# A bias row as two rounded parts, two products at other places and no filler product, in an adaLN, linear attention and expert block on eight cores

## Chip, cores and metric

The kernel runs on the 8 cores of one Trainium2 chip. Each core computes one batch of 256 tokens; no data pass between cores. The metric is the device time of the slowest core in microseconds (us). TensorE (PE in the rows), VectorE (DVE), ScalarE (ACT) and GpSimd (POOL) each work through a program of their own and wait for each other on semaphores; DMAs are issued by SyncE (SP) and by ScalarE.

## What is computed

Modulation, a layer norm, 12 attention layers without softmax, a second layer norm, and 8 experts of which each token uses two:

```python
mod = silu(c) @ wmod                       # sa, ca, ga, sb, cb, gb: one row of 128 per batch
h = layernorm(x) * (1 + ca) + sa           # x: 256 tokens x 128 channels per core
for i in range(12):                        # 16 heads of 8 channels
    q, k, v = split(h @ Wqkv[i].T + bqkv[i])
    y = (q @ k.T / sqrt(8)) @ v            # per head, no softmax
    h = y @ Wproj[i].T + bproj[i] + h
x = x + gated(ga) * h
h = layernorm(x) * (1 + cb) + sb
gate = softmax(h @ Wg.T); keep the two largest, divided by their sum
out = sum over e of gate[e] * ((a_e * sigmoid(b_e)) @ Wo.T + bo)   # a_e, b_e = split(h @ W1[e].T + b1[e])
x = x + gated(gb) * out
```

## The kernel before

Without a softmax the attention layers are linear in the tokens for given keys and values, so the kernel does not carry the tokens through the layers. It keeps 128 x 128 matrices: `t`, which maps the normalised tokens `w` to the state of the layer, and `u`, the Gram matrix of the tokens (with their sum) times `t`. All of it is fp32, 128 x 128 a product; every TensorE product goes through the helper `mm` (L336), so the rows tell products apart by their operands.

Ahead of the layers (L347 to L387 of TensorE's program): eight filler products of ones with ones (`keep_warm`, L348) run until the modulation's `silu_bc` is there. Two products give `one_ca` and `sa_mean` (`mod_bank`). One more filler follows (L355, `UNTIL_W = 1`), then a product of ones with `bkv_rows`, which spreads the second layer's key and value biases (one row of 256) over all 128 partitions of `rows_bank` (L357); ScalarE copies it to `bkv_sb[:, 1]` (L634). Then come the token products: the sum over tokens (`ones_g_bank`, two products, the first wants `w`'s first half from VectorE, the second `w`'s second half from ScalarE, L631) and the Gram matrix. VectorE makes `u0_shift` and `u0_t` from them, TensorE the first `k`, `q`, `gv`, `gq`, and `t0_t` and `u0_t` go through `ident` into `t_bank` and `u_bank`, where the layers add to them.

A layer on TensorE, in the order in which the code stands: `m` from `k` and `gv` (masked to heads by VectorE), `q` and `gq`, the first halves of the next `k` and `gv`, `s` and `gs` from `m`, `weights_ahead` (projection weights of one layer times key and value weights of the next, for two layers on, copied by ScalarE to `w_ahead`), the second halves of `k` and `gv`, the additions to `t` and `u`, and `lost_bias` (L395, one column: what the projection's bias adds to a query bias; ScalarE makes `bq_left` of it, L652). `lost_bias` stands once in a layer and twice in layer 0. VectorE copies `k`, `gv`, `t`, `u`, `m`, `q`, `gq` out of the banks, ScalarE `s`, `gs` and `w_ahead`, POOL prepares bias tiles (`gv_bias`, `gq_bias`, `u_bias`).

After the layers: the gains and the projection give `a` (`a_bank`, copied by ScalarE, L699), products of `w_t` with `a` give the attention's output, VectorE and ScalarE normalise it, `rstd_diag` products turn it, and VectorE makes the rounded `h_hi` and the rest `h_lo` (L930, L936). The experts take three fp32r products of 512 columns per expert and half of the tokens (`hidden_high`, `hidden_low`); a fourth, `bias(n)`, adds the bias `b1` of an expert from its rounded parts `b1_parts` into one of 8 banks (L399). `bias(0)` to `bias(5)` stand among the products that lead to `h_hi`.

ScalarE's queue begins with three DMAs (`c_mod_sb`, `bcol_sb`, `bkv_rows`), then the load of the sigmoid's table, two sigmoids and `silu_bc`. Nothing but this written order and the semaphores sets what runs when.

Of the kernel before, what the change touches and what calls it, by code (L numbers as in the profile page):

```python
# [7 lines left out]
P = 128  # L8
# [12 lines left out]
WARM_UP, UNTIL_W = 8, 1  # L21
# [3 lines left out]
def adaln_attention_moe(nc, x, c_mod, w_layer, b_kv, b_cols, wmod_rest, wg_t, w1_t, b1_sel, wo_t, bo_row, consts, out):  # L25
# [18 lines left out]
    BY_ACT = (8, 9, 10, 11, 13)  # L44

    with ExitStack() as ctx:
# [50 lines left out]
        bkv_sb, bkv_rows = sb("bkv_sb", [P, L, 2 * P]), sb("bkv_rows", [P, 4 * P])  # L97
        bcol_sb = sb("bcol_sb", [P, 2, L])
# [53 lines left out]
        names = """rows_cleared rows_mm bkv_first_ready wp_in x_in c_mod_in wmod_in bcol_in bkv_rows_in bkv_second_in bkv_third_in bkv_in b1_sel_in b1_cols_in b1_wide_in small_in  # L152
# [62 lines left out]
        def _(pool):  # L215
# [21 lines left out]

            nc.gpsimd.memset(head_fill[:], float(HEAD) ** -0.5).then_inc(S["mask_step"], 1)
# [7 lines left out]
            def bias_tiles(layer):  # L246
# [9 lines left out]
                if 1 < layer < LAST:  # L256
                    pool.wait_ge(S["bq_ready"], 2 * layer)
                    nc.gpsimd.tensor_scalar(gq_bias[:, layer, :], ones_g[:], bq_left[:, layer:layer + 1], None,  # L258
                                            ALU.mult).then_inc(S["gq_bias_ready"], 1)
# [74 lines left out]
        def _(pe):  # L334
# [20 lines left out]
            keep_warm(q_bank, UNTIL_W)  # L355
            pe.wait_ge(S["bkv_rows_in"], 16)
            mm(rows_bank[:, BOTH], ones[:], bkv_rows[:, 2 * P:4 * P]).then_inc(S["rows_mm"], 1)  # L357
# [28 lines left out]
            pe.wait_ge(S["bkv_first_ready"], 1)  # L386
            mm(u_bank[:, FIRST], ident[:], u0_t[:], stop=False)  # L387
# [21 lines left out]
            for layer in range(L):  # L409
# [44 lines left out]
                if layer + 2 <= LAST:  # L454
                    if layer == 0:
                        pe.wait_ge(S["ahead_ready"], 1)
                    else:
                        pe.wait_ge(S["bq_ready"], 2 * (layer + 1))
# [16 lines left out]
                if layer < LAST:  # L475
# [37 lines left out]
            pe.wait_ge(S["sel_ready"], 1)  # L513
            pe.wait_ge(S["b1_ready"], 1)
# [97 lines left out]
        def _(act):  # L612
# [3 lines left out]
            act.dma_start(bkv_rows[0:1, :], b_kv[0:2].rearrange("(o l) c -> o (l c)", o=1)).then_inc(S["bkv_rows_in"], 16)  # L616

# [15 lines left out]
            act.wait_ge(S["rows_mm"], 1)  # L633
            nc.scalar.activation(bkv_sb[:, 1, :], rows_bank[:, BOTH], ACT.Copy).then_inc(S["bkv_first_ready"], 1)  # L634
# [7 lines left out]
            nc.scalar.activation(beta_mean[:], beta[:], ACT.Copy, scale=1.0 / P).then_inc(S["beta_mean_ready"], 1)  # L642

# [5 lines left out]
            def copy_lost(layer):  # L649

                act.wait_ge(S["lost_done"], max(layer, 2))
# [11 lines left out]
            for layer in range(L):  # L663
# [21 lines left out]
                if layer == 0:  # L685
                    copy_lost(1)
# [6 lines left out]
                if layer + 2 <= LAST:  # L693
# [48 lines left out]
        def _(dve):  # L742
# [116 lines left out]
            nc.vector.tensor_copy(k[:], k_bank[:, FIRST]).then_inc(S["k_ready"], 1)  # L859
            dve.wait_ge(S["gv_done"], 1)  # L860
# [9 lines left out]
            for layer in range(L):  # L870
# [13 lines left out]
                elif layer < LAST:  # L884
# [6 lines left out]
                    if layer == 1:  # L891
                        copy_gq(bq_left[:, 1:2])
                    else:
                        dve.wait_ge(S["gq_bias_ready"], layer - 1)
# [189 lines left out]
```

## Time and profile before

| what | us |
|---|---|
| median of 3 runs (lowest, highest) | 71.60 (71.40, 71.64) |
| the profiled execution | 71.31 |
| its span, slowest core | 69.5 |
| its spans, all cores | 68.6 to 69.5 |
| TensorE busy | 65.7 (95%) |
| VectorE, ScalarE, POOL busy | 42.0, 37.3, 43.1 |

The span runs from the first to the last instruction of the slowest core; the execution's own time has 1.8 us more. A matmul's row gives its start and the time to its end, and matmuls overlap in the array, so how long TensorE is held by a product is read from one start to the next. An fp32 product stands as two instructions in the rows. The granted clock is 1.00 as a mean over each core; which of the two levels (1.2 and 2.4 GHz) a stretch has shows in the distance of equal products. In a row, the bracket is the engine's idle time before it and what ended that.

### The profile page before, as it was taken

The numbers are of one execution on the slowest core, as the hardware profiler recorded it, in microseconds if no ns is written. First come the engines' busy times: TensorE is split into PE (matmuls) and PEld (weight loads), VectorE is DVE, ScalarE is ACT, GpSimd is POOL, SyncE is SP. The second block draws the span as 40 slices with busy tenths as digits, with TensorE's granted clock in tenths as the row PEclk, the third lists the DMA queues.
The fourth block names the chain that finished last, engine by engine and source line by source line (L and its number), as shares of the span: only waits on it lengthen the run. The fifth ranks groups of instructions, "written<-read, shape, count | busy, mean of one in ns | idle before, by whom it ended". The sixth has DMA issues, their size and how long they took to land.

```text
span 69.5 us, 1486 instructions; the slowest of 8 cores (68.6 to 69.5 us)
## 1 busy us (share of the span) xinstructions
PE 65.7 (95%) x459; PEld 60.6 (87%) x459; DVE 42.0 (60%) x162; ACT 37.3 (54%) x119; POOL 43.1 (62%) x79
## 2 busy tenths in 40 slices
PE   3999999999999999999999999999999999999940
PEld 3998999999999999999999999888778787879930
DVE  0074454537282828685766858760795999878260
ACT  0653416344425252868695944794951799847400
POOL 6437080386966395999999997407007939997000
DMA  0897998999999989999730000000000000000002
GB/s 0 211 167 172 323 278 206 251 283 361 389 249 320 300 289 347 276 219 202 224 112 17 0 0 0 0 9 0 0 0 0 5 0 0 0 0 0 9 0 75
DMA packets 5002, 9.20 MB, mean 132 GB/s; under 512 B 1393, under 2 KB 2417, under 8 KB 4738
## 3 DMA queue, kind: packets, MB, share of 16 engines
q1 hardware_dynamic: 4560, 8.89, 45.3%
q10 hardware_dynamic: 434, 0.21, 1.0%
q8 instruction: 4, 0.07, 0.4%
q14 instruction: 4, 0.03, 0.2%
HBM read 8.97 MB, written 0.13 MB: 131 GB/s over the span
## 4 chain that ended last, share of the span: by engine, by line
PE 93%; DVE 2%; issue 1%; POOL 0%; DVEq 0%; POOLq 0%
PE bank L336 92%; PE bank L339 2%; DVE out_sb L1035 1%; DVE base L1029 1%; POOL ones L216 0%; DVEq L1027 0%; POOLq L1077 0%
## 5 line engine op out<-in xcount | busy, mean ns | idle before, releaser
L254 POOL TENSOR_SCALAR gv_bias<-bkv_sb,g_col 128x128 f32<-128x128 f32 x11 | 6.6, 602 | 4.5 <-ACT g_col L638 2.2
L781 DVE SCALAR_TENSOR_TENSOR k<-bkv_sb,bank 128x128 f32<-128x128 f32 x11 | 3.2, 288 | 10.2 <-PE bank L336 10.2
L258 POOL TENSOR_SCALAR gq_bias<-ones_g,bq_left 128x128 f32<-128x128 f32 x9 | 5.4, 602 | 4.8 <-ACT bq_left_mean L654 4.8
L675 ACT ACTIVATE s<-bank 128x128 f32<-128x128 f32 x12 | 3.3, 277 | 9.0 <-PE bank L336 8.9
L261 POOL TENSOR_SCALAR u_bias<-ones_g,beta 128x128 f32<-128x128 f32 x10 | 7.7, 768 | 0.0
L336 PE MATMUL bank<-w_sb,tu 128*128 128x128 f32 x44 | 6.9, 275 | 0.0
L953 DVE SCALAR_TENSOR_TENSOR gm<-bank,kept,sig 128x256 f32<-128x256 f32 x14 | 6.3, 478 | 0.8 <-ACT sig L713 0.8
L336 PE MATMUL bank<-tu,w_sb 128*128 128x128 f32 x42 | 6.7, 277 | 0.0
L336 PE MATMUL bank<-w_sb 128*128 128x256 f32 x22 | 6.6, 381 | 0.0
L713 ACT ACTIVATE sig<-bank 128x256 f32<-128x256 f32 x14 | 5.1, 382 | 2.0 <-PE bank L336 1.9
L646 ACT ACTIVATE w_ahead<-bank 128x256 f32<-128x256 f32 x11 | 4.2, 384 | 3.6 <-PE bank L336 3.6
L336 PEld LDWEIGHTS bank<-w_sb,tu 128*128 128x128 f32 x44 | 6.0, 192 | 0.1
L336 PEld LDWEIGHTS bank<-tu,w_sb 128*128 128x128 f32 x42 | 5.6, 192 | 0.1
L330 POOL TENSOR_TENSOR acc<-acc,gm 128x256 f32<-128x256 f32 x8 | 5.7, 753 | 0.0
L336 PE MATMUL bank<-w_hi,h_hi 128*128 128x512 f32 x14 | 5.6, 401 | 0.0
L336 PE MATMUL bank<-w_lo,h_hi 128*128 128x512 f32 x14 | 5.6, 398 | 0.0
L336 PE MATMUL bank<-gv,k 128*128 128x128 f32 x24 | 5.5, 310 | 0.0
L336 PE MATMUL bank<-w_hi,h_lo 128*128 128x512 f32 x14 | 5.4, 400 | 0.0
L336 PE MATMUL bank<-ones 128*128 128x128 f32 x18 | 4.4, 430 | 1.0 <-POOL ones L216 1.0
L875 DVE TENSOR_TENSOR m<-bank,head_mask 128x128 f32<-128x128 f32 x12 | 3.5, 292 | 2.8 <-PE bank L336 2.8
L652 ACT ACTIVATE bq_left<-bank,bcol_sb 128x1 f32<-128x1 f32 x11 | 2.9, 261 | 4.3 <-PE bank L336 3.9
L291 POOL TENSOR_TENSOR w_lo<-w_sb,w_hi 128x512 fp32r<-128x512 f32 x4 | 5.1, 1269 | 0.0
(208 smaller groups left out, 190.1 us busy)
## 6 DMA issues: line engine op xcount, KB each, us to landing
w_sb<-w_layer SPq DMA_DIRECT2D x11, 320.0 KB, 12.2
w_sb<-w_t SPq DMA_DIRECT2D x2, 1024.0 KB, 18.6
bkv_sb<-b_kv SPq DMA_DIRECT2D x2, 512.0 KB, 12.2
b_wide<-b_sel SPq DMA_DIRECT2D x1, 768.0 KB, 12.0
bkv_sb<-b_kv SPq DMA_DIRECT2D x1, 256.0 KB, 8.9
wmod_sb<-wmod_rest SPq DMA_DIRECT2D x1, 256.0 KB, 20.8
w_sb<-w_layer SPq DMA_DIRECT2D x1, 192.0 KB, 3.2
c_mod_sb<-c_mod ACTq DMA_DIRECT2D x1, 128.5 KB, 3.0
```

Source lines behind the costliest of these rows:

```text
L254: nc.gpsimd.tensor_scalar(gv_bias[:, layer, :], bkv_sb[:, layer, SECOND], g_col[:], None, ALU.mult).then_inc(S["gv_bias_ready"], 1)
L258: nc.gpsimd.tensor_scalar(gq_bias[:, layer, :], ones_g[:], bq_left[:, layer:layer + 1], None, ALU.mult).then_inc(S["gq_bias_ready"], 1)
L261: nc.gpsimd.tensor_scalar(u_bias[:, layer, :], ones_g[:], beta[:, layer:layer + 1], None, ALU.mult).then_inc(S["u_bias_ready"], 1)
L291: nc.gpsimd.tensor_tensor(w1_lo[:, e, :], w1_sb[:, e, :], f32(w1_hi[:, e, :]), ALU.subtract).then_inc(S["low_by_pool"], 1)
L330: nc.gpsimd.tensor_tensor(acc[:, t], before, gm[:, e, t], ALU.add).then_inc(S["acc_step"], 1)
L336: return nc.tensor.matmul(dst, lhs_t, rhs, start=start, stop=stop, skip_group_check=True)
L646: nc.scalar.activation(w_ahead[:, layer % AHEAD, :], spare_bank[:, BOTH], ACT.Copy).then_inc(S["ahead_ready"], 1)
L675: nc.scalar.activation(s[:], s_bank[:, FIRST], ACT.Copy).then_inc(S["s_ready"], 1)
L713: nc.scalar.activation(sig[:, n % SLOTS, :], slot(n)[:, H:H1], ACT.Sigmoid).then_inc(S["sig_ready"], 1)
L781: nc.vector.scalar_tensor_tensor(out=k[:], in0=bkv_sb[:, layer, FIRST], scalar=1.0 / P, in1=k_bank[:, FIRST], op0=ALU.mult, op1=ALU.add).t ...
L875: nc.vector.tensor_tensor(m[:], m_bank[:, FIRST], head_mask[:], ALU.mult).then_inc(S["m_ready"], 1)
L953: nc.vector.scalar_tensor_tensor(out=gm[:, e, t, :], in0=slot(n)[:, 0:H], scalar=kept[:, t, e:e + 1], in1=sig[:, n % SLOTS, :], op0=ALU.mu ...
```

## The change

The bias row of layer 1 comes a second time, as a DMA from the host's bias into partition 32 of `bkv_rows` (ScalarE's queue, behind the first). ScalarE rounds both rows to fp32r (`row_hi`), VectorE makes of them the negative rounded row and the negative rest (`row_parts`, rows 0 and 32, the others zero), and one fp32r product with `minus_ones` adds the two up on all partitions. It stands behind `t0_t`'s product; the fp32 product of ones with `bkv_rows` and the filler ahead of it are gone. ScalarE's copy of `rows_bank` moves behind `beta_mean`. `u0_t`'s product into `u_bank`, whose bank the row uses first, moves into layer 0, behind `weights_ahead(2)`. `lost_bias(2)` moves from layer 0 to layer 1; ScalarE's and VectorE's steps on `bq_left(2)` follow, and layer 2's `gq` takes its bias in one VectorE instruction in place of POOL's `gq_bias`. `bias(4)` moves ahead of the products that wait for `a`, and `bias(1)` to its old place between the two `rstd_diag` products.

ScalarE's first instructions, before (its lines are those of the old file; names are the tiles that it writes and reads):

```order
L613 DMA c_mod_sb<-c_mod 128x257
L614 DMA bcol_sb<-b_cols 128x24
L616 DMA bkv_rows<-b_kv 1x512 [waits rows_cleared]
L619 ACT_TABLE_LOAD
L619 ACTIVATE sig_c<-neg_half 128x1 [waits neg_half_built]
```

and with the change:

```order
L618 DMA c_mod_sb<-c_mod 128x257
L619 DMA bcol_sb<-b_cols 128x24
L621 DMA bkv_rows<-b_kv 1x512 [waits rows_cleared]
L622 DMA bkv_rows<-b_kv 1x256
L625 ACT_TABLE_LOAD
L625 ACTIVATE sig_c<-neg_half 128x1 [waits neg_half_built]
```

The second DMA of `bkv_rows` stands ahead of the table load. TensorE between the modulation and the first layer's inputs, before:

```order
L336 MATMUL bank<-silu_bc,c_mod_sb 128x128
L336 MATMUL bank<-ones 128x128
L336 MATMUL bank<-bkv_rows,ones 128x256 [waits bkv_rows_in]
L336 MATMUL bank<-w,ones 128x128 [waits w0_ready,wide_built]
L336 MATMUL bank<-w,ones 128x128 [waits w1_ready]
L336 MATMUL bank<-w 128x129 x2
```

and with the change:

```order
L341 MATMUL bank<-silu_bc,c_mod_sb 128x128
L341 MATMUL bank<-w,ones 128x128 [waits w0_ready,wide_built]
L341 MATMUL bank<-w,ones 128x128 [waits w1_ready]
L341 MATMUL bank<-w 128x129 x2
L341 MATMUL bank<-w_sb,t_t 128x128 [waits w_in0,t0_ready]
```

The token products now follow the modulation directly. TensorE in the second half of layer 0, from `weights_ahead(2)` to `m` of layer 1 (bank<-gv,k), before:

```order
L336 MATMUL bank<-w_sb 128x256 [waits w_in2,ahead_ready]
L336 MATMUL bank<-w_sb,tu 128x128 [waits u_ready]
L336 MATMUL bank<-w_ahead,s 128x128 [waits ahead_ready,s_ready]
L336 MATMUL bank<-w_ahead,gs 128x128 [waits gs_ready]
L336 MATMUL bank<-s,w_sb 128x128
L336 MATMUL bank<-gs,w_sb 128x128
L336 MATMUL bank<-bcol_sb,w_sb 128x1 [waits ahead_ready]
L336 MATMUL bank<-bcol_sb,w_sb 128x1
L336 MATMUL bank<-gv,k 128x128 [waits gv_ready,k_ready]
```

and with the change:

```order
L341 MATMUL bank<-w_sb 128x256 [waits w_in2,ahead_ready]
L341 MATMUL bank<-u_t,ident 128x128 [waits bkv_first_ready]
L341 MATMUL bank<-w_sb,tu 128x128 [waits u_ready]
L341 MATMUL bank<-w_ahead,s 128x128 [waits ahead_ready,s_ready]
L341 MATMUL bank<-w_ahead,gs 128x128 [waits gs_ready]
L341 MATMUL bank<-s,w_sb 128x128
L341 MATMUL bank<-gs,w_sb 128x128
L341 MATMUL bank<-bcol_sb,w_sb 128x1 [waits ahead_ready]
L341 MATMUL bank<-gv,k 128x128 [waits gv_ready,k_ready]
```

`u0_t`'s product has come in, and one of the two columns of `lost_bias` has gone; it stands at the end of layer 1 now. The diff, without the new names of tiles and semaphores:

```diff
+            nc.gpsimd.memset(f32(row_parts[:]), 0.0).then_inc(S["row_parts_built"], 1)
+            nc.gpsimd.memset(f32(minus_ones[:]), -1.0).then_inc(S["row_parts_built"], 1)
             nc.gpsimd.memset(head_fill[:], float(HEAD) ** -0.5).then_inc(S["mask_step"], 1)
...
-                if 1 < layer < LAST:
+                if 2 < layer < LAST:
                     pool.wait_ge(S["bq_ready"], 2 * layer)
...
             mm(mod_bank[:, SECOND], wmod_sa, silu_bc[:]).then_inc(S["mod_mm"], 1)
-            keep_warm(q_bank, UNTIL_W)
-            pe.wait_ge(S["bkv_rows_in"], 16)
-            mm(rows_bank[:, BOTH], ones[:], bkv_rows[:, 2 * P:4 * P]).then_inc(S["rows_mm"], 1)
...
             mm(t_bank[:, FIRST], ident[:], t0_t[:], stop=False)
-            pe.wait_ge(S["bkv_first_ready"], 1)
-            mm(u_bank[:, FIRST], ident[:], u0_t[:], stop=False)
+            pe.wait_ge(S["row_parts_ready"], 1)
+            pe.wait_ge(S["row_parts_built"], 2)
+            mm(rows_bank[:, BOTH], minus_ones[:], row_parts[:]).then_inc(S["rows_mm"], 1)
...
                     weights_ahead(layer + 2)
                 if layer == 0:
+                    pe.wait_ge(S["bkv_first_ready"], 1)
+                    mm(u_bank[:, FIRST], ident[:], u0_t[:], stop=False)
                     pe.wait_ge(S["u_ready"], 1)
                     next_gv()
...
-                        if layer == 0:
-                            lost_bias(1)
-                        lost_bias(layer + 2)
+                        if layer == 1:
+                            lost_bias(2)
+                        lost_bias(layer + 2 if layer > 0 else 1)
                 else:
                     pe.wait_ge(S["wp_wide_ready"], 1)
                     mm(a_bank[:, 0:WIDE], s[:], wp_wide[:], start=False).then_inc(S["a_done"], 1)
+                    pe.wait_ge(S["m_ready"], L)
+                    pe.wait_ge(S["sel_ready"], 1)
+                    pe.wait_ge(S["b1_ready"], 1)
+                    bias(4)
...
                 if t == 0:
-                    bias(4)
-            pe.wait_ge(S["xc1_ready"], NT)
-            bias(1)
+                    bias(1)
...
             act.dma_start(bkv_rows[0:1, :], b_kv[0:2].rearrange("(o l) c -> o (l c)", o=1)).then_inc(S["bkv_rows_in"], 16)
+            act.dma_start(bkv_rows[LOW_ROW:LOW_ROW + 1, 2 * P:4 * P], b_kv[1:2]).then_inc(S["low_row_in"], 16)
...
-            act.wait_ge(S["rows_mm"], 1)
-            nc.scalar.activation(bkv_sb[:, 1, :], rows_bank[:, BOTH], ACT.Copy).then_inc(S["bkv_first_ready"], 1)
+            act.wait_ge(S["bkv_rows_in"], 16)
+            act.wait_ge(S["low_row_in"], 16)
+            nc.scalar.activation(row_hi[:], bkv_rows[0:LOW_ROW + 1, 2 * P:4 * P], ACT.Copy).then_inc(S["row_rounded"], 1)
...
             nc.scalar.activation(beta_mean[:], beta[:], ACT.Copy, scale=1.0 / P).then_inc(S["beta_mean_ready"], 1)
+            act.wait_ge(S["rows_mm"], 1)
+            nc.scalar.activation(bkv_sb[:, 1, :], rows_bank[:, BOTH], ACT.Copy).then_inc(S["bkv_first_ready"], 1)
...
             nc.vector.tensor_copy(k[:], k_bank[:, FIRST]).then_inc(S["k_ready"], 1)
+            dve.wait_ge(S["row_rounded"], 1)
+            dve.wait_ge(S["row_parts_built"], 1)
+            nc.vector.scalar_tensor_tensor(out=row_parts[0:LOW_ROW + 1], in0=f32(row_hi[:]),
+                                           scalar=ident[0:LOW_ROW + 1, LOW_ROW:LOW_ROW + 1],
+                                           in1=bkv_rows[0:LOW_ROW + 1, 2 * P:4 * P], op0=ALU.mult,
+                                           op1=ALU.subtract).then_inc(S["row_parts_ready"], 1)
...
-                    if layer == 1:
-                        copy_gq(bq_left[:, 1:2])
+                    if layer < 3:
+                        copy_gq(bq_left[:, layer:layer + 1])
```

## Rows read from the trace of the kernel before

**Rows 1.** Spans and mean granted clock of two of the cores.
```profile
core 4: 69.5 us, clock 1.000
core 5: 69.3 us, clock 1.000
```

**Rows 2.** Stretch, then busy time and instructions by engine (PE first): core 4's layers.
```profile
9.85:45.35 35.50, 35.47 (x288) 33.94 (x287) 22.53 (x88) 19.69 (x66) 27.02 (x43) 1.00 0.69 202
```

**Rows 3.** Timeline of core 4, TensorE ahead of layer 0: start, us, instruction, count.
```profile
4.62 1.16 PE L336 MATMUL bank<-silu_bc,c_mod_sb 128*128 128x128 f32 x4
5.57 0.63 PE L336 MATMUL bank<-ones 128*128 128x128 f32 x2
6.00 1.06 PE L336 MATMUL bank<-bkv_rows,ones 128*128 128x256 f32 x2
6.85 0.81 PE L336 MATMUL bank<-w,ones 128*128 128x128 f32 x4
7.50 0.61 PE L336 MATMUL bank<-w 128*128 128x129 f32 x4
...
9.63 0.39 PE L336 MATMUL bank<-u_t,ident 128*128 128x128 f32 x2
9.85 0.43 PE L336 MATMUL bank<-gv,k 128*128 128x128 f32 x2
```

**Rows 4.** Timeline of core 5: modulation products, ScalarE's half of the tokens, `m`.
```profile
5.26 0.80 PE L336 MATMUL bank<-silu_bc,c_mod_sb 128*128 128x128 f32 x4 [0.42 <-ACT silu_bc L624]
...
6.28 0.49 ACT L631 ACTIVATE w<-xc,ones,rstd 128x128 f32<-128x128 f32 x1
...
9.59 0.43 PE L336 MATMUL bank<-gv,k 128*128 128x128 f32 x2
```

**Rows 5.** Timeline of core 4, ScalarE ahead of layer 0 (ACTq: its queue's issue).
```profile
1.23 0.45 ACTq L614 DMA_DIRECT2D bcol_sb<-b_cols  x1
1.71 0.53 ACTq L616 DMA_DIRECT2D bkv_rows<-b_kv  x1
2.28 1.28 ACT L619 ACT_TABLE_LOAD   x1 [2.28 <-POOL bkv_rows L218]
...
4.11 0.40 ACT L624 ACTIVATE silu_bc<-c_mod_sb,sig_c 128x128 f32<-128x128 f32 x1
...
5.93 0.50 ACT L631 ACTIVATE w<-xc,ones,rstd 128x128 f32<-128x128 f32 x1
```

**Rows 6.** DMA issues of core 4: size, median us from issue to landing.
```profile
bcol_sb<-b_cols ACTq DMA_DIRECT2D x1, 12.0 KB, 3.3
```

**Rows 7.** Timeline of core 4, VectorE's copies of `gv` for layers 0, 1 and 2.
```profile
9.38 0.29 DVE L861 COPY gv<-bank 128x128 f32<-128x128 f32 x1 [0.50 <-PE bank L336]
...
12.71 0.28 DVE L788 TENSOR_TENSOR gv<-bank,gv_bias 128x128 f32<-128x128 f32 x1
...
16.08 0.28 DVE L788 TENSOR_TENSOR gv<-bank,gv_bias 128x128 f32<-128x128 f32 x1
```

**Rows 8.** Instructions on `b_parts`, core 4: ns (least, median, most), starts, form.
```profile
L336 PE MATMUL bank<-b_parts,sel_r x9: 387/399/481, 49.3 to 60.9; 128*128 128x512 f32 x9
...
L849 DVE SCALAR_TENSOR_TENSOR b_parts<-b_hi,b_sel_sb x1: 774/774/774, 27.4 to 27.4; 16x512 fp32r<-16x512 f32 x1
```

**Rows 9.** Timeline of core 4, TensorE at the ends of layers 0 and 1.
```profile
12.89 0.50 PE L336 MATMUL bank<-bcol_sb,w_sb 128*128 128x1 f32 x4
13.26 0.47 PE L336 MATMUL bank<-gv,k 128*128 128x128 f32 x2
...
16.27 0.28 PE L336 MATMUL bank<-bcol_sb,w_sb 128*128 128x1 f32 x2
16.51 0.46 PE L336 MATMUL bank<-gv,k 128*128 128x128 f32 x2
```

**Rows 10.** Timeline of core 4: ScalarE's copy of `a`, VectorE's first `h_hi`.
```profile
47.87 0.28 ACT L699 ACTIVATE a<-bank 128x130 f32<-128x130 f32 x1 [0.58 <-PE bank L336]
...
50.51 0.41 DVE L930 TENSOR_SCALAR h_hi<-bank,one_cb,mod 128x128 fp32r<-128x128 f32 x1
```

More of the change, by code:

```diff
@@ L19 @@
 MIN_GATE = 0.25
-WARM_UP, UNTIL_W = 8, 1
+WARM_UP = 8
 AHEAD_BY = 3
@@ L44, in adaln_attention_moe @@
     BY_ACT = (8, 9, 10, 11, 13)
+    LOW_ROW = 32
     with ExitStack() as ctx:
@@ L97, in adaln_attention_moe @@
         bkv_sb, bkv_rows = sb("bkv_sb", [P, L, 2 * P]), sb("bkv_rows", [P, 4 * P])
+        row_hi, row_parts = sb("row_hi", [LOW_ROW + 1, 2 * P], F32R), sb("row_parts", [P, 2 * P], F32R)
+        minus_ones = sb("minus_ones", [P, P], F32R)
         bcol_sb = sb("bcol_sb", [P, 2, L])
@@ L150, in adaln_attention_moe @@
         base, out_sb = sb("base", [P, NT, P]), sb("out_sb", [P, NT, P])
-        names = """rows_cleared rows_mm bkv_first_ready wp_in x_in c_mod_in wmod_in bcol_in bkv_rows_in bkv_second_in bkv_third_in bkv_in b1_sel_in b1_cols_in b1_wide_in small_in
+        names = """rows_cleared row_parts_built row_rounded row_parts_ready rows_mm bkv_first_ready low_row_in wp_in x_in c_mod_in wmod_in bcol_in bkv_rows_in bkv_second_in bkv_third_in bkv_in b1_sel_in b1_cols_in b1_wide_in small_in
             out_stored ones_built neg_half_built plus_inv_built fills_built shapes_built mask_step mask_built wide_built
@@ L457, in _ @@
                     else:
-                        pe.wait_ge(S["bq_ready"], 2 * (layer + 1))
+                        pe.wait_ge(S["bq_ready"], 2 * (layer + 1) if layer > 1 else 2)
                     weights_ahead(layer + 2)
                 if layer == 0:
+                    pe.wait_ge(S["bkv_first_ready"], 1)
+                    mm(u_bank[:, FIRST], ident[:], u0_t[:], stop=False)
                     pe.wait_ge(S["u_ready"], 1)
@@ L512, in _ @@
                 mm(attn_dve[t][:, 0:WIDE], w_t[:, tokens(t)], a[:], start=False).then_inc(S["attn_done"], 1)
-            pe.wait_ge(S["sel_ready"], 1)
-            pe.wait_ge(S["b1_ready"], 1)
             bias(0)
@@ L649, in copy_lost @@
             def copy_lost(layer):
-                act.wait_ge(S["lost_done"], max(layer, 2))
+                act.wait_ge(S["lost_done"], max(layer, 3) if layer > 1 else 1)
                 nc.scalar.activation(bq_left[:, layer:layer + 1], lost(layer), ACT.Identity, scale=-1.0,
@@ L684, in _ @@
                     nc.scalar.activation(w_t[:], wt_bank[:, BOTH], ACT.Copy).then_inc(S["wt_ready"], 1)
-                if layer == 0:
-                    copy_lost(1)
+                if layer < 2:
+                    copy_lost(layer + 1)
                 if layer == LAST - 2:
@@ L692, in _ @@
                     round_weights(2 * (layer - 5))
-                if layer + 2 <= LAST:
+                if 0 < layer <= LAST - 2:
                     copy_lost(layer + 2)
@@ L890, in _ @@
                     dve.wait_ge(S["gq_done"], layer + 1)
-                    if layer == 1:
-                        copy_gq(bq_left[:, 1:2])
+                    if layer < 3:
+                        copy_gq(bq_left[:, layer:layer + 1])
                     else:
-                        dve.wait_ge(S["gq_bias_ready"], layer - 1)
+                        dve.wait_ge(S["gq_bias_ready"], layer - 2)
                         nc.vector.tensor_tensor(gq[:], gq_bank[:, FIRST], gq_bias[:, layer, :],
```

## Prediction

> **What bounds the kernel now.** I read the core spans first, then TensorE by stretches of core 4, then each engine's timeline ahead of the first layer. Core 4 is the slowest with 69.5 us, core 5 is next to it with 69.3 [rows 1]. The profiled execution took 71.31 us, so 1.8 us lie around the span; the median of the runs shown is 71.60, which is 0.29 above this execution. In the twelve layers TensorE is packed: of the 35.50 us from 9.85 to 45.35 it is busy for 35.47 [rows 2]. So whatever is put in there counts in full unless it falls on one of the short waits. Ahead of the layers it is otherwise. The loop begins with the product `m` of layer 0 (bank<-gv,k): at 9.85 on core 4, at 9.59 on core 5 [rows 3, 4]. From there to the end both need the same, 69.5 - 9.85 = 59.7 and 69.3 - 9.59 = 59.7. The core whose `m` comes last sets the time, and each 0.1 us at `m` is 0.1 us at the end.
>
> What makes `m` late differs from core to core. On core 5 it is data. ScalarE's half of the normalised tokens (`w`, L631) ends at 6.28 + 0.49 = 6.77, and `m` comes 2.82 later [rows 4]; those 2.82 are a chain (sum over tokens, `u0_shift`, `u0_t`, `gv`) that nothing in the change shortens. On core 4 the same half is there at 5.93 + 0.50 = 6.43 [rows 5], but `m` comes 3.42 later, since TensorE is late: the filler starts at 5.57, the bias row's product at 6.00, the token products only at 6.85 [rows 3]. Here TensorE still runs at its lower level (1.2 GHz): the filler takes 6.00 - 5.57 = 0.43, while a product of the same size takes 9.85 - 9.63 = 0.22 at 2.4 GHz [rows 3]. The 0.6 us that core 4 loses against core 5's chain is what the change can win.
>
> **The change, part by part.** *Filler and row product out.* They take 0.43 and 6.85 - 6.00 = 0.85 on core 4 [rows 3]. By this alone the first token product could start right behind the modulation and the second one at 6.43 + 0.1. `m` would come at about 6.43 + 2.82 = 9.25, somewhat later for the lower clock. Core 5 wins nothing, as it waits for its data.
>
> *A second DMA on ScalarE's queue.* The low row of the bias is a DMA of its own, issued by ScalarE ahead of its table load. These issues hold ScalarE up: `bkv_rows` is issued at 1.71 for 0.53, and the table load starts at 2.28, the issue before it started at 1.23 [rows 5]. So one more moves the table load by 0.48 (the distance of the two issues) to 0.57 (from the issue of `bkv_rows` to the load); I take 0.57, as the new one writes the same tile from one row too. It is no less than zero, since nothing leaves the queue. Behind it on ScalarE stand the load (1.28), both sigmoids, `silu_bc` (ends 4.51) and, past the modulation products, `w` at 5.93 [rows 5]. On core 4 `silu_bc` already sets the modulation: it ends at 4.51, and the products start at 4.62 [rows 3, 5]. So the whole chain shifts, and `w` ends at 6.43 + 0.57 = 7.00 in place of 6.43. Then `m` comes at 7.00 + 2.82 = 9.82, or up to 0.1 later as the clock rises only at about 7.3 (two products take 7.50 - 6.85 = 0.65 there, one of each level [rows 3]). Before it was 9.85. **The work taken off TensorE is given back as a wait for ScalarE: between -0.03 and +0.07 on core 4, I take 0.** On core 5 the load is followed by a wait for the modulation data (TensorE stands idle for 0.42 until `silu_bc` comes [rows 4]), so there the issue is hidden and `m` stays at 9.59.
>
> *Rounding, parts, copies.* ScalarE's `row_hi` waits for both DMAs. Behind it stand the copies of `ones_g` and `g_col`, and so all of `gv`. The queue's other small DMA took 3.3 us from issue to landing [rows 6]; an issue at 2.28 lands at 5.6, well ahead of 7.00. VectorE's `row_parts` stands between the copies of `k` and `gv`, where VectorE idles for 0.50 until TensorE delivers [rows 7]. The nearest row, the same operation on 16 x 512, takes 0.77 [rows 8]; half the columns are about 0.4, which fits, and the bound above is 0.77 - 0.50 = 0.27 late. POOL's two fills go into its idle time, ahead of a mask that is wanted only behind `m`. The product itself has one fp32r pass: 512 columns take 0.40 from start to end [rows 8], so 256 fit into the 0.22 that `u0_t`'s product leaves. I take 0 for all of these.
>
> *`u0_t`'s product goes into layer 0.* At 9.63 it was hidden: `gv` is copied at 9.38 + 0.29 = 9.67 [rows 7], and `m` starts some 0.15 behind such a copy (16.08 + 0.28 = 16.36, `m` at 16.51 [rows 7, 9]), so not before 9.82. In layer 0 it stands between two products that follow each other without a pause, and costs 0.22 there. For it the product `lost(2)` leaves the end of layer 0. The two start at 12.89, `m` of layer 1 follows at 13.26, so each takes 0.18 [rows 9]; but `gv` is copied at 12.71 + 0.28 = 12.99 [rows 7], so `m` could not start before 13.14, and only 0.12 is won. Layer 0: +0.10. In layer 1 `lost(2)` joins `lost(3)`, which starts at 16.27 [rows 9]. Two of them end at 16.27 + 0.37 = 16.64 against 16.51, so +0.13. Together **+0.23 on every core**; the least is 0.10 (only one of the two tails is full), the most 0.22 + 0.18 = 0.40.
>
> *The two bias products at the other end.* `bias(4)` goes to where TensorE waits for `a`, which ScalarE copies from 47.87 to 48.15 [rows 10]. `bias(1)` moves within a stretch that waits for VectorE, since the first expert product needs `h_hi`, ready at 50.51 + 0.41 = 50.92 [rows 10]. It was hidden before and stays so. 0, at the most 0.05 either way.
>
> **The sum.** Core 4: 0 + 0.23 + 0 = +0.23; core 5: 0 + 0.23 = +0.23, still behind core 4. Against its own execution 71.31 + 0.23 = 71.54. Executions above this one are probably those in which a core's clock rises later still. Before, 1.28 us of filler and row product stand in that stretch; after, less does, so there I take 0.1 off the loss at most. On the median of 71.60 this is 71.74 to 71.83; I say 71.8, a loss at the edge of what a measurement of this kernel can tell from no change (about 0.3%, 0.2 us).
>
> **Rivals.** *The issue costs ScalarE nothing* (it is taken up while the load runs). For it: the trace of before has no fourth issue on this queue. Against it: the load starts 0.04 behind the end of the issue. Then core 4 falls to at most 9.4, core 5 decides with 9.59 + 0.23 = 9.82 against 9.85, and the time is 71.6; where late clocks made the median, 71.4. *The moved products find waits*, and the 0.23 is not paid: 71.5 to 71.6. Against it speaks the packed stretch. *The clock stays down*, the one on the far side: much slower. After the change an early core pauses twice before its clock has risen: from the end of the fillers at 4.62 to the modulation at 4.62 + 0.57, and from the end of the first token product (5.19 + 0.86 + 0.43 = 6.48) to 7.1. If the clock then stays at 1.2 GHz as far as `m`, eight products (one over tokens, two of the Gram matrix, five of layer 0's inputs) take 0.43 in place of 0.22: 8 x 0.21 = 1.7, of which the chain's own waits hide some 0.3. That gives 71.6 + 0.23 + 1.4 = 73.2. It decides only on a core whose clock has not risen by about 6.5; core 4 would be such, core 5 not. Against it: on core 5 the clock rose during the modulation products (four passes in 0.80, against 1.16 on core 4) in spite of a pause of 0.42 [rows 3, 4]. The Trainium skill ("TensorE: Matmul & The Clock Gate", section "Part 1: The HAM clock gate (the "warmup" mystery)") says that "the default state is throttled, and activity releases the throttle", so by it pauses in the warm-up can only hurt; core 5's row agrees only so far that one pause was not enough.
>
> **How the numbers follow.** Forecast 0.50 (71.65 to 71.95, half of it over 71.81); issue free 0.18 (71.4 to 71.65); moved products free 0.10 (71.5 to 71.65); clock stays down 0.17 (72.7 to 73.3); the rest 0.05. Faster by over 0.3% (under 71.39): 0.07 + 0.03 = 0.10. Slower (over 71.81): 0.25 + 0.17 + 0.03 = 0.45. Within: 0.45. Range 71.4 to 72.1: it leaves out the clock case and the far ends of the others.
>
> **What would show it.** The table load near 2.85 and `w` ending near 7.0 on the cores whose modulation data come early; TensorE idle ahead of the second token product; `m` of layer 0 at 9.8 on core 4's like and unchanged on core 5's; from `m` to `m` 3.51 in layer 0 and 3.38 in layer 1, against 13.26 - 9.85 = 3.41 and 16.51 - 13.26 = 3.25; the same rest after them. A table load that has not moved, or layers as long as before, would prove me wrong towards faster; token products at 0.43 apiece beyond 7.5 towards much slower.

## The result and the profile after

The changed kernel takes 72.38 us (median of 4, 72.15 to 72.48), the kernel before 71.50 in the same session: a ratio of 1.0138 (95%: 1.0088 to 1.0188). The profiled execution took 72.48 us, 1.17 more than the one before (71.31). Forecast were 71.8 and a range up to 72.1.

The spans of the cores (compare [rows 1]) show at once where the time is:

```profile
core 0: 69.1 us, clock 1.000
core 1: 70.7 us, clock 1.000
core 2: 69.0 us, clock 1.000
core 3: 68.6 us, clock 1.000
```

Seven cores are between 68.6 and 69.4, no slower than before. One is at 70.7, and each of the four executions has such a core (1, 2, 1 and 6; 7 as well in the second). Ratios here and below compare executions within 1.5% of a kernel's fastest, so where most executions are without such a core the ratio mostly leaves out those with one, and two executions in which a whole die was at 74.9 us or more are in no count. TensorE's timeline of that core 1, ahead of layer 0 (it answers to [rows 3]):

```profile
4.90 1.22 PE L341 MATMUL bank<-silu_bc,c_mod_sb 128*128 128x128 f32 x4
6.16 1.46 PE L341 MATMUL bank<-w,ones 128*128 128x128 f32 x4
7.41 1.07 PE L341 MATMUL bank<-w 128*128 128x129 f32 x4
8.27 0.63 PE L341 MATMUL bank<-w_sb,t_t 128*128 128x128 f32 x2
8.70 0.64 PE L341 MATMUL bank<-bkv_rows,plus_inv 128*128 128x128 f32 x2
...
9.98 0.57 PE L341 MATMUL bank<-bkv_rows,ones_g 128*128 128x128 f32 x2
10.39 0.39 PE L341 MATMUL bank<-u_t,w_sb 128*128 128x128 f32 x2
10.61 0.39 PE L341 MATMUL bank<-t_t,ident 128*128 128x128 f32 x2
...
11.03 0.46 PE L341 MATMUL bank<-gv,k 128*128 128x128 f32 x2
```

and of core 0, whose modulation starts 0.05 earlier:

```profile
4.85 1.22 PE L341 MATMUL bank<-silu_bc,c_mod_sb 128*128 128x128 f32 x4
5.98 1.28 PE L341 MATMUL bank<-w,ones 128*128 128x128 f32 x4
7.10 0.61 PE L341 MATMUL bank<-w 128*128 128x129 f32 x4
...
9.42 0.46 PE L341 MATMUL bank<-gv,k 128*128 128x128 f32 x2
```

On core 1 the products follow each other at 0.43 (8.27, 8.70) up to 10.39 and at 0.22 from there (10.39, 10.61): the clock stays at 1.2 GHz until the product for `gq`. On core 0 it rises at about 7. (Its wait behind the first token product is too short for a bracket; from start to start it is about 0.2.) `m` of layer 0 comes at 11.03 and at 9.42; the latest one before was at 9.85 [rows 3]. From `m` to the end it is 59.6 as before, so 11.03 - 9.85 = 1.18 is the whole loss.

ScalarE on core 0, for [rows 5]:

```profile
1.73 0.53 ACTq L621 DMA_DIRECT2D bkv_rows<-b_kv  x1
2.29 0.24 ACTq L622 DMA_DIRECT2D bkv_rows<-b_kv  x1
2.56 1.28 ACT L625 ACT_TABLE_LOAD   x1 [2.56 <-issue]
...
4.39 0.40 ACT L630 ACTIVATE silu_bc<-c_mod_sb,sig_c 128x128 f32<-128x128 f32 x1
...
6.22 0.49 ACT L637 ACTIVATE w<-xc,ones,rstd 128x128 f32<-128x128 f32 x1
```

The second DMA's issue takes 0.24, not 0.53, and moves table load and `silu_bc` by 0.28. TensorE at the ends of layers 0 and 1 on core 0, for [rows 9]:

```profile
11.38 0.39 PE L341 MATMUL bank<-u_t,ident 128*128 128x128 f32 x2
...
12.72 0.28 PE L341 MATMUL bank<-bcol_sb,w_sb 128*128 128x1 f32 x2
12.96 0.46 PE L341 MATMUL bank<-gv,k 128*128 128x128 f32 x2
...
15.96 0.50 PE L341 MATMUL bank<-bcol_sb,w_sb 128*128 128x1 f32 x4
16.32 0.47 PE L341 MATMUL bank<-gv,k 128*128 128x128 f32 x2
```

Layer 0 takes 12.96 - 9.42 = 3.54 and layer 1 3.36. On cores 5 and 6, which begin early, layer 0 takes 4.38 and 3.87, as TensorE pauses ahead of a product that on core 5 waits for weights (last section).

### The profile page after: what moved, and what is told of

Its sections match the earlier page's. It is cut to its first block, busy times and chain, and to the rows that moved or that the text cites. A ratio compares the mean times of both kernels' runs of the same rounds, so it can differ in the third digit from the quotient of the medians.

```text
span 70.7 us, 1486 instructions; the slowest of 8 cores (68.6 to 70.7 us)
## 1 busy us (share of the span) xinstructions
PE 66.9 (95%) x456; PEld 61.4 (87%) x456; DVE 43.6 (62%) x163; ACT 37.6 (53%) x120; POOL 42.7 (60%) x80
## 4 chain that ended last, share of the span: by engine, by line
PE 88%; ACT 3%; ACTq 2%; DVE 2%; issue 1%; DVEq 0%
PE bank L341 87%; ACT L625 2%; PE bank L344 2%; DVE out_sb L1051 1%; ACTq L621 1%; ACTq L619 1%; ACT silu_bc L630 1%; ACTq L618 1%; DVE base L1045 1%; ACTq L622 0%; ACT sig_c L628 0%; ACT sig_c L625 0%; DVEq L1043 0%; ACTq L627 0%
## 5 line engine op out<-in xcount | busy, mean ns | idle before, releaser
L263 POOL TENSOR_SCALAR gq_bias<-ones_g,bq_left 128x128 f32<-128x128 f32 x8 | 4.8, 601 | 6.2 <-ACT bq_left_mean L663 6.2
L668 ACT ACTIVATE w_hi<-w_sb 128x512 fp32r<-128x512 f32 x8 | 5.0, 625 | 0.0
```

Source lines behind the costliest of these rows:

```text
L668: nc.scalar.activation(w1_hi[:, e, :], w1_sb[:, e, :], ACT.Copy).then_inc(S["w1_rounded"], 1)
```

## The experiments

A core with a span of 70.0 us or more is called late here. In the profiled executions its first product at 2.4 GHz comes at 9.9 to 10.7, on all other cores at 3.9 to 7.4; none lies between. All runs, counted:

| kernel | executions | with a late core | late cores | ratio to before (95%) |
|---|---|---|---|---|
| before, the experiments' sessions | 127 | 4 | 4 of 1016 | 1 |
| changed, both runs | 9 | 8 | 16 of 72 | 1.0138 (1.0088 to 1.0188), first run |
| e1, filler back | 13 | 1 | 1 of 104 | 1.0001 (0.9986 to 1.0016) |
| e2, before without filler | 12 | 2 | 2 of 96 | 0.9979 (0.9960 to 0.9998) |
| e3, no second DMA | 12 | 7 | 12 of 96 | 0.9982 (0.9949 to 1.0015) |
| e4, `u0_t` at its old place | 5 | 5 | 7 of 40 | 1.0183 (1.0157 to 1.0210) |
| f1, filler and `u0_t` back | 12 | 1 | 2 of 96 | 0.9979 (0.9957 to 1.0002) |
| f2, and `lost_bias(2)` back | 11 | 1 | 2 of 88 | 0.9989 (0.9968 to 1.0009) |
| f3, before with the DMA issue | 12 | 1 | 1 of 96 | 1.0017 (0.9995 to 1.0039) |
| f4, filler between token products | 12 | 7 | 10 of 96 | 1.0003 (0.9975 to 1.0030) |
| g1, filler taken from ahead | 6 | 6 | 12 of 48 | 1.0140 (1.0090 to 1.0190) |
| g2, nine fillers ahead | 12 | 1 | 1 of 96 | 0.9995 (0.9970 to 1.0019) |
| g4, one row | 12 | 4 | 4 of 96 | 1.0030 (1.0001 to 1.0059) |
| h1, f1 with early fills | 12 | 2 | 2 of 96 | 0.9978 (0.9950 to 1.0006) |
| h2, only early fills | 5 | 5 | 8 of 40 | 1.0159 (1.0131 to 1.0186) |
| h3, h1 with one row | 13 | 4 | 4 of 104 | 0.9973 (0.9952 to 0.9994) |
| i1, h1 with nine fillers | 12 | 0 | 0 of 96 | 0.9988 (0.9971 to 1.0005) |

**The changed kernel again**, in the session of g1 and g2.

> The changed kernel as it is, on the same chip as the others: how often a core is late, for comparison with their counts. By the four executions so far (5 late cores of 32, one at least in each): 12 to 18% of the cores, a late core in three executions of four or more, 72.2 to 72.5.

Median 72.33, late cores in 4 of 5 executions, 11 cores of 40 (28%, more than the 12 to 18% expected). The one execution without took 71.04, the kernel before 71.05: where no core was late, the change cost nothing.

**e1: the filler back.**

```diff
             mm(mod_bank[:, SECOND], wmod_sa, silu_bc[:]).then_inc(S["mod_mm"], 1)
+            keep_warm(q_bank, 1)
```

> The changed kernel with one filler product back behind the modulation; nothing else is undone. Two theories of the late core (its clock rises at 10.36 and its m of layer 0 starts at 11.03, in place of 9.0 to 9.4 on the others). Theory W: between 4.8 and 7 us TensorE has too little to do, because the filler and the row's product (1.28 us at the lower level) are gone. Then 0.43 of them back is enough on most cores: no core above 70.0 us, m of layer 0 at 9.6 at the latest, 71.0 to 71.5 us. Theory P: it is the new pause of 0.02 to 0.07 between the fillers and the modulation, which the second DMA on ScalarE's queue makes. That pause stays, so in most executions one core is still at 70.4 to 70.7 and the time is 72.1 to 72.5.

71.10, one late core of 104, as theory W has it. This run differs from the changed kernel by the filler alone, so the late cores come from what TensorE does ahead of the layers. That one core shows a pause ahead of the modulation, from its late `c`:

```profile
5.08 1.22 PE L341 MATMUL bank<-silu_bc,c_mod_sb 128*128 128x128 f32 x4 [0.26 <-ACT silu_bc L631]
6.10 0.63 PE L341 MATMUL bank<-ones 128*128 128x128 f32 x2
6.74 1.19 PE L341 MATMUL bank<-w,ones 128*128 128x128 f32 x4
```

**e2: the kernel before without its filler.**

```diff
-            keep_warm(q_bank, UNTIL_W)
```

> The kernel before without its one filler product behind the modulation; the row's fp32 product stays where it was. Theory W: a third of the work is gone (0.43 of 1.28 us), so late cores are possible but rarer than in the changed kernel: at most one execution in three with a core above 70.0, median 71.1 to 71.6; on cores with early data m of layer 0 comes up to 0.43 earlier than 9.85. Theory P: no second DMA, no pause ahead of the modulation, so never a late core, 71.1 to 71.5. If a core is above 70.0 in every execution (72.1 to 72.5), the one filler alone kept the clock.

70.99; late cores in 2 of 12 executions. The filler alone did not hold the clock. That the row's product behind it fills most of the same stretch is the likely reason; on the late core of this run's profile `c` was late, and the modulation starts at 5.36, 0.53 behind the fillers.

**e3: no second DMA.**

```diff
-            act.dma_start(bkv_rows[LOW_ROW:LOW_ROW + 1, 2 * P:4 * P], b_kv[1:2]).then_inc(S["low_row_in"], 16)
...
-            act.wait_ge(S["low_row_in"], 16)
```

> The changed kernel without the second DMA of the bias row; the low part of that row is left out of the result, all instructions behind it stay. The table load should start 0.27 earlier (2.29 in place of 2.56), silu_bc end at 4.51 in place of 4.79 and the modulation follow the fillers at 4.62 with no pause where c arrives early. Theory W: as much work is missing as in the changed kernel, so one core is still above 70.0 in most executions: 72.0 to 72.5. Theory P: no late core, and the 0.27 are won besides: 70.9 to 71.2.

12 late cores of 96 and a median of 72.22. The pause that the DMA makes ahead of the modulation is not needed for late cores; theory P falls. That it adds some is not excluded: 12 of 96 is less than 16 of 72.

**f3: the issue alone**, in the kernel before.

```diff
+            act.dma_start(low_row[32:33, :], b_kv[1:2]).then_inc(S["low_row_in"], 16)
```

> The kernel before with one more small DMA on ScalarE's queue ahead of the table load (the bias row into a tile that nothing reads). What the issue costs alone: by the prediction 0.57, then silu_bc ends at 5.08 in place of 4.51 on cores with early data and, since filler and row product follow without a pause there, m of layer 0 comes 0.4 to 0.5 later than 9.85: 71.4 to 71.6 us. By the trace of the changed kernel 0.27: 71.1 to 71.3. Theory W (too little work raises the clock late): no work is missing, so no core above 70.0. Theory P (the pause ahead of the modulation): a core above 70.0 in most executions, 72.2 or more.

71.17 against 71.02, one late core. Core 4:

```profile
2.29 0.24 ACTq L619 DMA_DIRECT2D low_row<-b_kv  x1
2.56 1.28 ACT L622 ACT_TABLE_LOAD   x1 [2.56 <-issue]
...
4.39 0.40 ACT L627 ACTIVATE silu_bc<-c_mod_sb,sig_c 128x128 f32<-128x128 f32 x1
```

So the issue delays by 0.28 again, and P falls from the other side too.

**f4: the same filler, between the token products.**

```diff
+            keep_warm(q_bank, 1)
             pe.wait_ge(S["w1_ready"], 1)
```

> The changed kernel with the filler product not behind the modulation but between the two token products, where TensorE waits for ScalarE's half of the tokens. Theory W (the amount of work counts, not which of the pauses it fills): late cores as rare as with the filler behind the modulation, at most one execution in ten, 71.0 to 71.3 us. If the pause between modulation and first token product is the one that counts, a core above 70.0 in most executions, 72.1 to 72.5.

10 late cores of 96, against 1 of 104 with the same filler behind the modulation: the amount of work alone does not decide, and theory W falls in this form. The pause behind the modulation stays, and the filler comes only behind the first token product. None of this run's late cores stands in its profile, so that this is the reason is argued from g1 and g2, not shown here.

**g1 and g2: where the filler stands.** In g1 one filler is moved from ahead of the modulation to behind it; in g2 there is one more ahead and none behind. g1:

```diff
-WARM_UP = 8
+WARM_UP = 7
...
+            keep_warm(q_bank, 1)
```

> The changed kernel with one of its eight fillers ahead of the modulation taken from there and put behind the modulation: as much work as in the changed kernel, at another place. Pause ahead of the modulation 0.43 longer (the fillers end at 4.19 in place of 4.62), pause behind it shorter by 0.43 on a core at the lower level. Theory S (what counts is the sum of TensorE's pauses between 4.6 and 7): the sum stays, so late cores as in the changed kernel, in most executions, 72.1 to 72.6. Theory B (the pause right behind the modulation counts): as rare as with the filler added behind it, at most one execution in ten, 71.0 to 71.2.

12 late cores of 48 (25%, 22% in the changed kernel): as theory S has it, and B falls, since the pause behind the modulation was filled. Two cores of this run show one thing more, first core 6, then core 0:

```profile
4.83 1.22 PE L341 MATMUL bank<-silu_bc,c_mod_sb 128*128 128x128 f32 x4 [0.42 <-ACT silu_bc L631]
5.84 0.64 PE L341 MATMUL bank<-ones 128*128 128x128 f32 x2
6.27 1.28 PE L341 MATMUL bank<-w,ones 128*128 128x128 f32 x4
7.34 1.07 PE L341 MATMUL bank<-w 128*128 128x129 f32 x4
```
```profile
4.83 1.22 PE L341 MATMUL bank<-silu_bc,c_mod_sb 128*128 128x128 f32 x4 [0.42 <-ACT silu_bc L631]
5.84 0.63 PE L341 MATMUL bank<-ones 128*128 128x128 f32 x2
6.27 0.97 PE L341 MATMUL bank<-w,ones 128*128 128x128 f32 x4
7.08 0.61 PE L341 MATMUL bank<-w 128*128 128x129 f32 x4
```

Up to 6.27 they agree to 0.01, and behind it core 6 pauses some 0.15 longer; core 0 is at 2.4 GHz by 7.08, core 6 not before 10.7. The likely reading is that each core has a moment of its own, and that the pauses set on how many it is missed; what that moment hangs on is not shown. g2:

```diff
-WARM_UP = 8
+WARM_UP = 9
```

> The changed kernel with nine fillers ahead of the modulation in place of eight, and none behind. On a core at the lower level they end at 5.05 and not 4.62, so where c arrives early the modulation starts at 5.05 in place of 4.85 to 4.90 and the pause behind it shrinks by about 0.2. Theory S: all of the pause ahead of the modulation is filled (0.2 to 0.3), late cores rare, at most one execution in five: 71.1 to 71.3, of which up to 0.2 is the later modulation. Theory B: 0.1 to 0.3 of pause stays behind the modulation, late cores in at least half of the executions, 72.2 or more as a median.

71.10, one late core of 96, with no filler behind the modulation: S again.

How far does S go? It was tested by counts of late cores; core by core it can be read from the starts of TensorE's instructions, as what lies between two of them beyond the 0.21 that a pass of 128 columns takes at 1.2 GHz (an estimate from the traces of all profiled executions). Between 3.5 and 7.0, or the rise if it came earlier, the twelve late cores lost 0.90 to 1.36 us by this, core 1 of the changed kernel 1.09. The 55 cores that rose between 6.4 and 7.4 lost 0.06 to 1.32: 42 of them less than any late core, 13 as much as one; the other 77 had risen by 6.1. So long pauses go with late cores, but which of the cores that pause is late stays open. Idle brackets and busy shares don't show it: by busy time core 1 worked for 2.19 of the 2.30 us from 4.6 to 6.9, since a product's modelled end covers short pauses behind it.

**h2: POOL's two fills ahead of `rstd`, nothing else.** In the changed kernel VectorE's `w` is stretched. First VectorE and POOL on core 0 of the changed kernel, then VectorE on core 4 of the kernel before:

```profile
5.38 0.45 DVE L766 TENSOR_SCALAR w<-xc,rstd 128x128 f32<-128x128 f32 x1 [0.61 <-POOL rstd L234]
...
5.30 0.31 POOL L241 MEMSET row_parts<- 128x256 f32 x1
```
```profile
5.53 0.29 DVE L757 TENSOR_SCALAR w<-xc,rstd 128x128 f32<-128x128 f32 x1 [0.61 <-POOL rstd L231]
```

```diff
+            nc.gpsimd.memset(f32(row_parts[:]), 0.0).then_inc(S["row_parts_built"], 1)
+            nc.gpsimd.memset(f32(minus_ones[:]), -1.0).then_inc(S["row_parts_built"], 1)
             pool.wait_ge(S["neg_half_built"], 1)
             pool.wait_ge(S["eps_done"], 1)
```

> The changed kernel with nothing but the two fills moved ahead of rstd. By theory F the first token product can start up to 0.16 earlier on a core whose modulation is done by then, so the pause behind the modulation shrinks by up to 0.16. By theory S (the sum of TensorE's pauses between 4.6 and 7) late cores then become rarer, but not rare, as the filler removed 0.43 and this only 0.16: from some 25% of the cores to 5 to 15%, still one in most executions, 71.5 to 72.4. If late cores are as rare as with the filler, the fills were the main cause; if as frequent as before, the 0.16 doesn't count.

`w` is back at 0.29, but 8 of 40 cores are late, about as many as in the changed kernel and more than the 5 to 15% that S had here. Late core 2 shows the likely reason:

```profile
5.85 0.75 PE L341 MATMUL bank<-w,ones 128*128 128x128 f32 x2
6.76 0.80 PE L341 MATMUL bank<-w,ones 128*128 128x128 f32 x2 [0.16 <-ACT w L637]
```

The first token product follows the modulation directly, and TensorE waits for ScalarE's half instead. The pause moved; the sum, 1.02 by the starts, hardly shrank.

**e4 and f2: the layers.** `u0_t`'s product ahead of `m` again, the row's product behind it in another half of the bank:

```diff
             mm(t_bank[:, FIRST], ident[:], t0_t[:], stop=False)
+            mm(u_bank[:, FIRST], ident[:], u0_t[:], stop=False)
...
                 mm(m_bank[:, FIRST], k[:], gv[:]).then_inc(S["m_done"], 1)
+                if layer == 0:
+                    mm(rows_bank[:, BOTH], minus_ones[:], row_parts[:]).then_inc(S["rows_mm"], 1)
```

> The changed kernel with u0_t's product back ahead of m of layer 0 and the row's fp32r product right behind that m, in another half of the bank. From m to m layer 0 should fall from 3.54 by u0_t's 0.22 and rise by the row's one pass, 0.11, so 3.43 (the step that costs u0_t's product at its full 0.22 in layer 0). If a wait of layer 0 hid part of u0_t's product, layer 0 stays at 3.5 or more. The clock: as in the changed kernel by theory W and by theory P, one core above 70.0 in most executions, so 72.2 to 72.4 in time.

Layer 0 falls from 3.54 to 3.41, by 0.13, which is 0.22 less the row's pass of about 0.1. On core 1:

```profile
9.49 0.43 PE L342 MATMUL bank<-gv,k 128*128 128x128 f32 x2
9.68 0.37 PE L342 MATMUL bank<-row_parts,minus_ones 128*128 128x256 f32 x1
9.88 0.59 PE L342 MATMUL bank<-w_sb 128*128 128x256 f32 x2
...
12.90 0.35 PE L342 MATMUL bank<-gv,k 128*128 128x128 f32 x1
```

The time doesn't show it, since late cores set it.

> The changed kernel with both repairs: one filler product back behind the modulation, and u0_t's product back ahead of m of layer 0 with the row's product behind that m. If the two repairs add up: a late core in at most one execution in ten (the filler alone: 1 of 104 cores), layers 0 to 3 of 3.41, 3.36, 3.20 and 3.20, so 0.13 less than with the filler alone (71.10): 70.9 to 71.0 us, 0.1 to 0.2% under the kernel before. If the filler's gain hung on what follows it, late cores stay in most executions: 72.2 to 72.4.

70.86 against 71.02. In the trace the two repairs add up: layers 0 to 3 take 13.17, against 13.30 with the filler alone. In the time the gain over the kernel before is not clear of chance, as the interval reaches 1.0002.

f2 undoes `lost_bias(2)` besides:

```diff
-                        if layer == 1:
-                            lost_bias(2)
-                        lost_bias(layer + 2 if layer > 0 else 1)
+                        if layer == 0:
+                            lost_bias(1)
+                        lost_bias(layer + 2)
```

> The run with both repairs, and lost_bias(2) besides back at the end of layer 0, with gq_bias of layer 2 back on POOL. From m to m: layer 1 falls from 3.36 to 3.25 and layer 2 from 3.20 to 3.15. Layer 0 rises from 3.41 by one column product, 0.12 to 0.18. Layer 3 is 3.41 in the kernel before (VectorE pauses 0.19 ahead of a copy of u_bank with nothing to wait for) and 3.20 in the changed one. If that pause comes and goes with the instructions that lost_bias(2) moves, it is back here: 3.41, and the time is 0.1 to 0.2 above the run with both repairs. If it comes from how many instructions stand ahead of it on VectorE (the new row_parts), layer 3 stays at 3.20 and the time is within 0.1.

From `m` to `m`: layer 0 3.53, layer 1 3.25, layer 2 3.15 (3.24 on one core), layer 3 3.20. So the column product is worth 0.12 at the end of layer 0 and 0.11 at that of layer 1, and `gq` of layer 2 in one VectorE instruction costs 0.05. The median is 0.2 above f1's where 0.1 at most was expected, but the two intervals overlap. Layer 3 doesn't come back to 3.41, so VectorE's pause there doesn't hang on what `lost_bias(2)` moves; it seems to go with how many instructions and waits stand ahead of it, and why is open. Before (core 4) and changed (core 0):

```profile
19.45 0.29 DVE L797 TENSOR_TENSOR tu<-bank,beta_mean 128x128 f32<-128x128 f32 x1
...
19.93 0.29 DVE L803 TENSOR_TENSOR tu<-bank,u_bias 128x128 f32<-128x128 f32 x1 [0.19 <-issue]
```
```profile
19.30 0.29 DVE L806 TENSOR_TENSOR tu<-bank,beta_mean 128x128 f32<-128x128 f32 x1
19.53 0.29 DVE L812 TENSOR_TENSOR tu<-bank,u_bias 128x128 f32<-128x128 f32 x1
```

**h1, g4, h3, i1: a version under both kernels?** h1 is f1 with the early fills.

> The run with both repairs, and POOL's two new fills (row_parts, minus_ones) moved ahead of rstd, into POOL's idle time before 4.5. In the changed kernel VectorE's first half of the tokens (w) takes 0.45 where it took 0.29, and the 0.30 fill of row_parts runs on POOL at that very time. If the fill stretches it (theory F), w is back at 0.29, it comes 2.19 behind the start of the statistics in place of 2.35, m of layer 0 comes up to 0.16 earlier on cores whose data come late, and the time falls from 70.86 to 70.7 to 70.8. If the stretch has another cause, w stays at 0.45 and the time at 70.9.

`w` takes 0.28 to 0.29, the cause is the fill. The time is 71.01, where 70.7 to 70.8 was expected, and 0.9978 of before, where f1's was 0.9979: the 0.16 doesn't reach the end measurably.

g4 is f1 with both rounded parts from the one row:

```diff
-            act.dma_start(bkv_rows[LOW_ROW:LOW_ROW + 1, 2 * P:4 * P], b_kv[1:2]).then_inc(S["low_row_in"], 16)
...
+            mm(rows_bank[:, BOTH], ones_r[:], row_parts[:, 0:2 * P], stop=False)
...
+                    mm(rows_bank[:, BOTH], ones_r[:], row_parts[:, 2 * P:4 * P], start=False).then_inc(S["rows_mm"], 1)
```

> The run with both repairs, without the second DMA: both rounded parts are made from the one row that is there, side by side in one tile, and two fp32r products add them up, the first between the two products of gv, where TensorE waits 0.10 for ones_g, the second behind m of layer 0. If the second DMA's 0.27 counts on the cores that set the time, silu_bc ends at 4.51, m of layer 0 comes at 9.2 to 9.3 on cores at the lower level with early data, and the time is 70.6 to 70.8. If cores with late data set it (m at 9.5 whatever ScalarE does before), 70.8 to 70.9, as with both repairs. Layer 0 stays at 3.41.

71.38, a miss. (`u0_t`'s product starts in the same bank between the two, and the rounded part of the row is probably lost from the result by it; the instructions are all there.) `silu_bc` ends at 4.51, but the fill is twice as wide, takes 0.52, and `w` on core 0 takes more still:

```profile
5.36 0.66 DVE L768 TENSOR_SCALAR w<-xc,rstd 128x128 f32<-128x128 f32 x1 [0.61 <-POOL rstd L234]
```

VectorE has one wait less ahead of the layers than in f1, and layer 3 is back at 3.40. h3 puts both right, with the two products side by side behind `m` and the early fills.

> The run with both repairs and the early fills, without the second DMA: both rounded parts are made from the one row that is there, side by side, and two fp32r products right behind m of layer 0 add them up. silu_bc ends 0.27 earlier where c is early, and the pause ahead of the modulation is gone there, so late cores should be rarer still (at most 1 in 100). Layer 0 is 0.11 longer than with one product, 3.52, if nothing hides it; cores with late data win nothing from the missing DMA. So 70.7 to 70.9; below 70.7 only if cores with early data set the time.

Layer 0 3.52, layer 3 3.20, 0.9973 where no core is late, but late cores in 4 of 13 executions: 71.21 against 71.18 over all. At most 1 late core in 100 was expected, 4 of 104 came; on the late core of the profile `c` was late, and the modulation starts 0.90 behind the fillers. i1 fills both pauses instead, h1 with `WARM_UP = 9`:

> The run with both repairs and the early fills, with nine fillers ahead of the modulation in place of eight, besides the one behind it. Theory S (the sum of TensorE's pauses between 4.6 and 7 decides): both pauses are filled on cores with early data, only cores whose c comes late still pause, so at most 1 late core in 100; what it costs is up to 0.2 on cores at the lower level with early data, which don't set the time: 70.8 to 71.0 us as a median over all executions, against 71.0 to 71.2 before. If late cores stay at 2 in 100 or more, they come from cores with late data and no filler ahead of the modulation helps; if the time rises above the kernel before, the fillers are no longer hidden.

No late core in 12 executions, 70.98 against 71.08 over all, and 0.9988 (0.9971 to 1.0005): level with the kernel before, within its interval. None of 96 against h1's 2 of 96 is not clear of chance either.

## Why the prediction was wrong

**The step that failed is the weighing of the clock.** "The clock stays down" was among the rivals with 0.17, outside the range; it decides 8 of 9 executions. Its condition was a core "whose clock has not risen by about 6.5; core 4 would be such, core 5 not". In the profiled execution cores 0, 1, 2 and 7 were such, and one of them was late. The prediction asked whether core 4 would rise, and took core 5, which rose in spite of a pause of 0.42 [rows 4], as a sign against. But the slowest of eight cores sets the time, and each of them runs the risk. If 16 of 72 cores (22%) are late, and independently, an execution has none with 0.78 to the eighth power, 14%. A rival that needs one core of eight is not judged by one core's trace. The Trainium skill ("TensorE: Matmul & The Clock Gate", section "Part 1: The HAM clock gate (the "warmup" mystery)") says that activity releases the throttle; by it pauses in the warm-up can only hurt, and g1, g2 and i1 agree: 12 of 48, 1 of 96 and 0 of 96 late cores with the pauses moved, shortened and filled.

**Its price** was 1.4 on top of 9.82 and 0.23 in the layers. Measured, `m` comes 4.25 behind the end of ScalarE's `w` on core 1 (11.03 - 6.78) and 2.71 on core 0 (9.42 - 6.71): 1.54. The slow products were priced about right, but the pauses ahead of them were not as told: 0.28 ahead of the modulation and 0.10 ahead of the second token product on core 1, from start to start, in place of 0.57 and 0.6, and a third of 0.25 behind the modulation that the rival didn't have. What the price was added to was too high: 0.4 by `m` (9.42, not 9.82), 0.2 by the layers, and 0.3 as it was counted from the median and not from the profiled execution. Hence 73.2 in place of 72.4.

**The issue on ScalarE's queue** was mis-sized: 0.57 forecast, 0.28 measured (changed kernel, f3). Its neighbour's 0.53 [rows 5] was not its price, though both write one row. So `w` ends at 6.71 and not 7.00, and `m` on cores like core 4 at 9.42, not 9.82. TensorE's wait ahead of the second token product came, but as 0.2 on core 0 in place of 0.6.

**Layers 0 and 1** were right: 3.54 and 3.36, forecast 3.51 and 3.38; e4 and f2 show their parts. What was not foreseen: +0.05 in layer 2 and -0.21 in layer 3 (a pause of VectorE that goes with its program's length). Layers 0 to 3 took 13.22 before and take 13.30 now, +0.08 in place of +0.23.

**Rounding and `row_parts`** were hidden, as said: `row_parts` took 0.47, and `m` comes 2.71 behind `w` on core 0, not later than the 2.82 on core 5 before. **POOL's fills** were not free: in POOL's idle time, but beside VectorE's `w`, which grew from 0.29 to 0.45. The Trainium skill ("SBUF — State Buffer", section "Who interferes with whom") says that GpSimd and a VectorE instruction in its two-port mode exclude each other for the whole instruction; here `w` ends 0.22 behind the fill (5.38 + 0.45 against 5.30 + 0.31), and again 0.22 behind the wider fill in g4 (5.36 + 0.66 against 5.28 + 0.52). That agrees, though no row shows the mode that `w` runs in. **The end of the kernel** is as it was: from the last `m` 23.95 to 24.09, before 23.94 to 24.22.

**Core 5's like**, with data as late, doesn't stand in the profiled execution; the closest is core 4 of the changed kernel's second run, whose statistics start at 4.30 and `m` at 9.70, 5.40 later, against 5.21 on core 5 before. It was forecast unchanged; 0.16 of that is `w`.

## What to carry to other kernels

Work that looks like filler ahead of a dense stretch can be what raises TensorE's clock: before it is taken out, ask for every core, not for the slowest one, what TensorE does in the microseconds before its clock rises, and multiply the risk of one core by the number of cores. When a filler is the cure, its place counts besides its amount: the same one left 1 late core of 104 or of 96 in two places and 10 of 96 in a third. Put it where TensorE pauses before the clock has risen, and count late cores over many executions. An idle engine is not a free place for a fill if a neighbour's instruction on the chain gets longer beside it.

## What was not expected of the hardware

Of two cores with the same TensorE starts to 0.01 us up to 6.27 one rose at about 7, the other at 10.7 (g1). An issue of a one-row DMA took 0.53 and the next one 0.24 on the same queue. A fill on POOL stretched VectorE's `w` from 0.29 to 0.45 and a fill of twice the width to 0.66. VectorE's pause of 0.19 in layer 3, which waits for nothing that the profile shows, came and went with one instruction or wait more ahead of it. And where `m` comes early, the next thing is late: on core 5 of the changed kernel `weights_ahead(2)` on TensorE waits 0.61 for the weights of layer 2:

```profile
11.27 0.67 PE L341 MATMUL bank<-w_sb 128*128 128x256 f32 x2 [0.61 <-DMA w_sb<-w_layer]
```
